# The experts of layer 1 as ring uses inside the passes of attention, the shared expert inside routing

### What is the reference?

```python
xn = _layernorm(x)
x = x + L1_attn(xn) + L1_ffn(xn)

def L1_ffn(x):        # 2048 tokens, 16 experts, the best 2 of each token, F = 176
    probs = softmax(x @ router_w + router_b)
    vals, idx = top_k(probs, 2);  vals = vals / (sum(vals) + 1e-9)
    pos = (cumsum(one_hot(idx)) * one_hot(idx)).sum(1) - 1      # place in the expert
    within = pos < C                                            # C = 320
    expert_inputs = zeros(16, C, 128).at[idx, clip(pos)].add(x_pair * within)
    expert_outputs = vmap(_mlp)(expert_inputs, w_gate, w_up, w_down)
    gathered = expert_outputs[idx, clip(pos)] * (vals * within)
    return x + _mlp(x, sw_gate, sw_up, sw_down) + sum over the 2 choices of gathered
# _mlp(h, wg, wu, wd) = silu(h @ wg) * (h @ wu) @ wd
# L1_attn: 16 heads of 64; scores = Sc - silu(Su), Su from term1 and a sigmoid lookahead,
# causal softmax, values, out @ W_out
```

### What does the change do?

The expert stage is gone. The shared expert's loads, products, tanh and gating are inside routing, between the links of VectorE's chain and ahead of the placement product on TensorE, with seven banks in turn. Scatter moves to GpSimd's program at the start of attention. Passes 4 to 19 each run one expert in six ring uses: et (transposes), eg0, eg1, eu1, eu0, ed. Weights and slot rows have two buffers each, loaded by SyncE up to two passes ahead. The gather follows the last store and writes into the storage of `xn_tok` and `xn2T`.

```diff
         route1(nc, keep, banks, m1, w1[0], sem, slots_in)
-        experts1(nc, keep, banks, m1, sem, slots_in, slots_out)
-        attention1(nc, keep, banks, w1, sem, slots_out, out)
+        attention1(nc, keep, banks, w1, m1, sem, slots_in, slots_out, out)
...
# route1, TensorE (ahead of pe.wait_ge(r1_cnt, 1) and the placement products)
+                def hidden(i):
+                    for c, (a, z) in enumerate(parts):
+                        for j, w in ((2 * c, wgate), (2 * c + 1, wup)):
...
+                            pe.matmul(bank_s(i, j)[0:z - a, :], w[:, a:z], xn2T[:, i, :], start=True, stop=True).then_inc(gu_mm, 1)
+                def down(i):
+                    pe.wait_ge(hid_up, 2 * i + 2)
...
+                hidden(0)
+                hidden(1)
+                down(0)
+                hidden(2)
+                down(1)
+                hidden(3)
+                down(2)
+                down(3)
...
# route1, VectorE: silu, gated and shared_out between the links
+                def best(k):
                     link(red(val[:, k, :], pr[:, :, :], AX.X, ALU.max))
                     link(tt(hit[:, :, :], pr[:, :, :], over_e(val[:, k, :]), ALU.is_equal))
+                    silu(k, 0)
...
+                shared_out(2)
+                shared_out(3)
                 dve.wait_ge(r1_pos, 1)
...
# attention1
+        PE_EXPERT = """G0 qu G1 U0 L3 G2 C0 qc ku U1 C1 vu v1 kc T01 v0 T21 U2 T00 L2 C2 T30 L0 T31 L1 T20 D T10 T11 et V
+            eg0 eg1 eu1 eu0 O ed""".split()
+        ACT_EXPERT = """G0 qu. G1 ... L1 T20 X11 T10 T11 et. V eg0. eg1. ed.""".split()
+        DVE_EXPERT = """G0 G1 qu. ... L1 L0 N10 N11 D eg0. eg1. eu1. eu0. O""".split()
+        E_FROM = 4
...
+                    e = u - E_FROM
+                    if 1 <= e <= E1:
+                        store(e - 1)
+                        if e + 1 < E1:
+                            expert_weights(e + 1)
+                            slots(e + 1)
...
# attention1, GpSimd
+                for k in range(TOPK):
+                    for t in range(NT):
+                        pool.indirect_dma_start(slots_in, ..., keep["xn_tok"][:, t, :], ...).then_inc(scatter_st, 16)
+                pool.wait_ge(scatter_st, 16 * TOPK * NT)
+                for j in range(2):
+                    pool.wait_ge(res_st[j], 16 * (E1 // 2))
                 for t in range(NT):
                     for k in range(TOPK):
-                        pool.indirect_dma_start(got[:, k, t, :], None, slots_out,
+                        pool.indirect_dma_start(got[k][:, t, :], None, slots_out,
...
# attention1, TensorE
+                def expert(u, o):
...
+                        pe.wait_ge(gate_ld[j], 2 * n + 32)
+                        pe.wait_ge(*emptied(u, "et"))
+                        a, z = parts[int(o[2])]
+                        w = wgate if o[1] == "g" else wup
+                        mm = pe.matmul(bank[0:z - a, 0:SPAN], w[:, j, a:z], xT[:, :], start=True, stop=True)
```

More of the change, by code:

```diff
@@ L775, in route1 @@
     router_w, router_b = m1[:2]
+    sw_gate, sw_up, sw_down = m1[5:]
     with ExitStack() as st:
@@ L793, in route1, with bank_s @@
         zeros = sb("zeros1", [P, SLOTS * D // P])
+        wgate, wup = (sb(n, [P, F1]) for n in ("wgate_s", "wup_s"))
+        wdown = sb("wdown_s", [P, 2, D])
+        hid = sb("hid_s", [P, 2, 2, S])
+        sh_ld, gu_mm, tanh_up, silu_up, hid_up, dn_mm, dn_up, own_up = (sem(n) for n in "sh_ld gu_mm tanh_up silu_up hid_up dn_mm dn_up own_up".split())
+        parts = ((0, P), (P, F1))
         x1_stats, x1_rstd, x1_rows, x1_T, x1_up, r1_ld, r1_const, r1_mm, r1_chain, r1_exp, r1_cnt, r1_pos, zero_st = (sem(n) for n in """x1_stats x1_rstd x1_rows x1_T x1_up r1_ld r1_const r1_mm r1_chain
             r1_exp r1_cnt r1_pos zero_st""".split())
-        logits, places = banks[4], banks[5]
+        logits, places = banks[4][:, 0:NT * E1], banks[4][:, NT * E1:2 * NT * E1]
+        SEVEN = [banks[n] for n in (0, 1, 2, 3, 5, 6, 7)]
+        def bank_s(i, j):
+            return SEVEN[(4 * i + j) % 7]
         with nc.Block() as block:
@@ L802, in _ @@
                 sp.dma_start(rb[:, :], router_b.partition_broadcast(P)).then_inc(r1_ld, 16)
+                sp.dma_start(wgate[:, :], sw_gate).then_inc(sh_ld, 16)
+                sp.dma_start(wup[:, :], sw_up).then_inc(sh_ld, 16)
+                sp.dma_start(wdown[:, 0, :], sw_down[0:P, :]).then_inc(sh_ld, 16)
+                sp.dma_start(wdown[0:FR, 1, :], sw_down[P:F1, :]).then_inc(sh_ld, 16)
                 load_qkv1(sp, keep, W_qkv, 0)
@@ L840, in _ @@
                 mm.then_inc(r1_mm, 1)
+                def hidden(i):
+                    for c, (a, z) in enumerate(parts):
+                        for j, w in ((2 * c, wgate), (2 * c + 1, wup)):
+                            before = 4 * i + j - 7
+                            if before >= 0:
+                                k, q = divmod(before, 4)
+                                if q == 2:
+                                    pe.wait_ge(dn_up, k + 1)
+                                elif q == 0:
+                                    pe.wait_ge(silu_up, 2 * k + 1)
+                                else:
+                                    pe.wait_ge(hid_up, 2 * k + (q + 1) // 2)
+                            pe.matmul(bank_s(i, j)[0:z - a, :], w[:, a:z], xn2T[:, i, :], start=True, stop=True).then_inc(gu_mm, 1)
+                def down(i):
+                    pe.wait_ge(hid_up, 2 * i + 2)
+                    for t in range(TB):
+                        o = bank_s(i, 2)[:, t * P:(t + 1) * P]
+                        pe.matmul(o, hid[:, i % 2, 0, t * P:(t + 1) * P], wdown[:, 0, :], start=True, stop=False)
+                        mm = pe.matmul(o, hid[0:FR, i % 2, 1, t * P:(t + 1) * P], wdown[0:FR, 1, :], start=False, stop=True)
+                    mm.then_inc(dn_mm, 1)
+                pe.wait_ge(sh_ld, 64)
+                hidden(0)
[6 more added lines that the diff above has]
+                down(3)
                 pe.wait_ge(r1_cnt, 1)
@@ L858, in _, with tanh_ @@
                     nc.scalar.activation(keep["x_hi"][:, b, :], banks[b][:, :], ACT.Identity).then_inc(x1_up, 1)
+                def tanh_(i, c):
+                    a, z = parts[c]
+                    if i >= 2:
+                        act.wait_ge(dn_mm, i - 1)
+                    act.wait_ge(gu_mm, 4 * i + 2 * c + 1)
+                    nc.scalar.activation(hid[0:z - a, i % 2, c, :], bank_s(i, 2 * c)[0:z - a, :], ACT.Tanh,
+                                         scale=0.5).then_inc(tanh_up, 1)
                 act.wait_ge(r1_chain, 3)
                 nc.scalar.activation(pr[:, :, :], lg[:, :, :], ACT.Exp).then_inc(r1_exp, 1)
+                for i in range(B):
+                    tanh_(i, 0)
+                    tanh_(i, 1)
                 act.wait_ge(keep["wqkv_ld"], 16 * len(KINDS))
@@ L891, in over_k, with silu, gated, shared_out @@
                     return a.unsqueeze(1).to_broadcast([P, TOPK, NT])
+                def silu(i, c):
+                    a, z = parts[c]
+                    v = hid[0:z - a, i % 2, c, :]
+                    dve.wait_ge(tanh_up, 2 * i + c + 1)
+                    nc.vector.scalar_tensor_tensor(out=v, in0=v, scalar=1.0, in1=bank_s(i, 2 * c)[0:z - a, :],
+                                                   op0=ALU.add, op1=ALU.mult).then_inc(silu_up, 1)
+                def gated(i, c):
+                    a, z = parts[c]
+                    v = hid[0:z - a, i % 2, c, :]
+                    dve.wait_ge(silu_up, 2 * i + c + 1)
+                    dve.wait_ge(gu_mm, 4 * i + 2 * c + 2)
+                    nc.vector.tensor_tensor(v, v, bank_s(i, 2 * c + 1)[0:z - a, :], ALU.mult).then_inc(hid_up, 1)
+                def shared_out(i):
+                    v = x_tok[:, TB * i:TB * i + TB, :].rearrange("p t d -> p (t d)")
+                    dve.wait_ge(dn_mm, i + 1)
+                    nc.vector.scalar_tensor_tensor(out=v, in0=bank_s(i, 2)[:, :], scalar=0.5, in1=v,
+                                                   op0=ALU.mult, op1=ALU.add).then_inc(dn_up, 1)
                 tt, red = nc.vector.tensor_tensor, nc.vector.tensor_reduce
+                dve.wait_ge(x1_rows, B)
+                tt(x_tok[:, :, :], x_tok[:, :, :], xn_tok[:, :, :], ALU.add).then_inc(own_up, 1)
+                dve.wait_ge(own_up, 1)
                 dve.wait_ge(r1_ld, 32)
@@ L904, in _ @@
                 link(tt(pr[:, :, :], pr[:, :, :], over_e(esum[:, :]), ALU.mult))
-                for k in range(TOPK):
+                def best(k):
                     link(red(val[:, k, :], pr[:, :, :], AX.X, ALU.max))
                     link(tt(hit[:, :, :], pr[:, :, :], over_e(val[:, k, :]), ALU.is_equal))
+                    silu(k, 0)
                     link(tt(hit[:, :, :], hit[:, :, :], over_t(rev[:, :]), ALU.mult))
+                    silu(k, 1)
                     link(red(first[:, k, :], hit[:, :, :], AX.X, ALU.max))
```

(172 more changed lines are left out.)

173 lines of the change are left out of this document (3 added, 170 removed).

### Where does the old version spend its time?

One profiled execution on the slowest core, in us unless ns is written; L12 is line 12 of the kernel. 1 busy time (PEld: TensorE's weight loads), 2 busy tenths in 40 slices (PEclk: granted clock), 3 DMA queues, 4 the chain that ended last, 5 costly groups with the idle time before them and its releaser, 6 DMA issues.

```text
span 1946.0 us, 25987 instructions
## 1 busy us (share of the span) xinstructions
PE 1572.9 (81%) x8234; PEld 956.9 (49%) x8234; DVE 1080.3 (56%) x3747; ACT 993.1 (51%) x2172; POOL 246.4 (13%) x230
## 2 busy tenths in 40 slices
PE   5779789788789475644598998989989989899896
PEld 4334334334334332222366666666666666666664
DVE  3665565665665631111265756756667666575664
ACT  1564554554554101111165766756667566576663
POOL 1213123123223460000250000000000000000000
PEclk9899899898898577666699999999999999999998
DMA  1000000000000110111110000000000000000000
GB/s 41 8 16 13 5 18 9 8 18 7 11 12 0 63 57 26 44 46 46 41 27 1 10 1 3 8 1 11 1 8 4 1 10 1 11 1 1 2 12 12
DMA packets 37746, 29.94 MB, mean 15 GB/s; under 512 B 4110, under 2 KB 35633, under 8 KB 37520
## 3 DMA queue, kind: packets, MB, share of 16 engines
q1 hardware_dynamic: 35600, 25.16, 4.2%
q0 software_dynamic: 2048, 3.52, 0.6%
HBM read 20.94 MB, written 8.40 MB: 15 GB/s over the span
## 4 chain that ended last, share of the span: by engine, by line
PE 32%; ACT 11%; DVE 6%; issue 3%; DVEq 0%
PE bank L1413 4%; PE bank L1346 4%; PE bank L1441 4%; PE bank L1432 4%; PE bank L1371 3%; ACT probT L1528 3%; PE bank L1338 3%; PE bank L1384 3%; ACT rows L1523 2%; PE bank L1452 2%; PE bank L1333 2%; ACT own_qc L1497 2%; PE bank L1421 2%; DVE rows L1608 1%; DVE rows L1616 1%
## 5 line engine op out<-in xcount | busy, mean ns | idle before, releaser
L1413 PE MATMUL bank<-look,term 128*128 128x512 f32 (+3 forms) x512 | 157.3, 440 | 1.1 <-DVE rows L1608 1.1
L1432 PE MATMUL bank<-ident,rows 128*128 128x128 f32 x640 | 118.5, 284 | 39.8 <-ACT probT L1528 39.5
L1608 DVE SCALAR_TENSOR_TENSOR rows<-rows,bank 128x512 f32<-128x512 f32 (+1 forms) x192 | 111.0, 592 | 71.0 <-ACT rows L1516 71.0
L1528 ACT ACTIVATE probT<-bank 128x128 f32<-128x128 f32 (+3 forms) x256 | 111.1, 434 | 72.6 <-PE bank L1432 66.5
L1523 ACT ACTIVATE rows<-rows,low 128x384 f32<-128x384 f32 (+3 forms) x256 | 143.3, 560 | 3.6 <-DVE low L1616 2.8
L432 PE MATMUL bank<-x,w 128*128 128x512 f32 x256 | 130.4, 646 | 12.7 <-ACT x L526 12.7
L707 DVE BATCH_NORM_STATS2 stats<-bank 128x6 f32<-128x128 f32 x256 | 56.9, 284 | 134.6 <-PE bank L415 134.6
L1516 ACT ACTIVATE rows<-bank 128x512 f32<-128x512 f32 (+1 forms) x192 | 94.1, 525 | 68.6 <-PE bank L1421 68.0
L1109 DVE SCALAR_TENSOR_TENSOR twice<-th,bank 128x321 f32<-128x321 f32 (+3 forms) x40 | 21.0, 526 | 180.1 <-ACT th L1071 180.1
L1616 DVE CUSTOM_DVE_ANT_0 rows<-rows,bank 128x384 f32<-128x384 f32 (+3 forms) x256 | 116.1, 480 | 5.3 <-DVE rows L1608 0.5
L539 ACT ACTIVATE h<-bank,par_ffn 128x512 f32<-128x512 f32 x128 | 88.0, 687 | 56.9 <-PE bank L432 56.6
(11 more groups left out here) (252 smaller groups left out, 3638.0 us busy)
## 6 DMA issues: line engine op xcount, KB each, us to landing
w<-in_L_attn_W SPq DMA_DIRECT2D x16, 256.0 KB, 2.7
wqkv<-in_L_attn_W_qkv SPq DMA_DIRECT2D x48, 64.0 KB
slots_in<-zeros SPq DMA_DIRECT2D x1, 2568.0 KB, 7.6
rows<-slots_in SPq DMA_DIRECT2D x8, 321.0 KB
slots_out<-res SPq DMA_DIRECT2D x8, 321.0 KB
wgate<-in_L_ffn_w_gate SPq DMA_DIRECT2D x8, 176.0 KB, 15.8
wup<-in_L_ffn_w_up SPq DMA_DIRECT2D x8, 176.0 KB, 3.3
x_tok<-in_L_attn_x SPq DMA_DIRECT2D x4, 256.0 KB, 3.9
```

Source lines behind the costliest of these rows:

```text
L1413: pe.matmul(su_bank[h][:, cols(I)], term[:, h, blk(I)], look[:, h, I, 0:(I + 1) * P], start=(I == ROUNDS[R][0]), stop=False)
L1432: mm = pe.transpose(turn[:, blk(K)], round_rows(u, ROUND_OF[I], h)[:, LEFT[I] + K * P:LEFT[I] + (K + 1) * P], ident[:, :])
L1528: nc.scalar.activation(probT[:, h, 0:I + 1, blk(I)], turn[:, 0:(I + 1) * P].rearrange("p (k i) -> p k i", i=P), ACT.Identity).then_inc(pt_ ...
L1608: nc.vector.scalar_tensor_tensor(out=v, in0=v, scalar=1.0, in1=su_bank[h][:, 0:WIDTH[R]], op0=ALU.add, op1=ALU.mult).then_inc(u_up, 1)
```

### How fast was the old version?

| | |
|---|---|
| time, median of 3 | 1943.81 us (1942.87 to 1945.69) |
| the profiled execution, own time | 1947.78 us |
| span of its profile | 1946.0 us, mean granted clock 0.908 |
| busy over the span | PE 81%, DVE 56%, ACT 51%, POOL 13% |
| granted clock in 40 slices | `9899899898898577666699999999999999999998` |
| TensorE busy, 1100 to 1300 us | 183.07 of 200 us |
| TensorE busy, 860 to 900 us | 17.31 of 40 us, clock 0.59 |

### What was expected?

It took attention as TensorE-bound (about 92% busy) and the 269 us expert stage as bound by no engine: 1943.8 - 249 + 62 = 1757 us, 8 in 10 between 1741 and 1779, chance of faster 0.98.

### Did it help?

Run time went down by 8.3%.

| | before | after |
|---|---|---|
| time, median | 1944.75 us | 1784.98 us (1782.16 to 1789.8) |
| ratio to before | | 0.917, 95% interval 0.9128 to 0.9212 |
| span of the profile, granted clock | 1946.0 us, 0.908 | 1785.6 us, 0.948 |
| first product of attention | 954.42 us | 708.35 us |
| passes 4 to 20, 17 of them | 512.5 us | 585.5 us |

A pass is taken from one output step of TensorE to the next, so the work of the 16 experts falls into 17 of them. The spans differ by 160.4 us: 246.1 us are gained ahead of attention, 73.0 us go to the 16 experts (4.6 us each) and 13.1 us to pass 21; the rest is less than one microsecond.

A forecast was written before the change was run, and what follows sets the result against it.

The forecast's parts named there:

- The main cause: Between routing and attention: the 269 us expert stage, bound by no engine, is removed, so attention starts 249 us earlier.
- waits for loads: Old expert stage: during its 269 us TensorE waits for loads, the scatter and, over the last 16.7 us, the final store.
- Routing ends near 705 us, 20 us later: Routing: the shared expert's products run on TensorE to 699 us, with placement and VectorE's last links behind; 20 us given back.
- 6 us a batch: Shared expert in routing: each of four uses, four 512-column and eight 128-column products, takes about 6 us on TensorE.
- Each expert costs 3.9 us of its pass: Passes 4 to 19: products, transposes and about 1.1 us of waiting, less waits saved, net 3.9 us an expert, 62 in all.
- The six down products: Expert's work in passes 4 to 19: six 128-column products take 1.5 us, priced from four that took 1.13 us.
- Scatter and gather end passes before they are needed: Passes of attention: scatter and gather finish passes ahead of their use, so no time was added for them.
- The sum: Whole kernel: 1943.8 less 249 ahead of attention plus 62 for the experts gives 1757 us.

### Why the forecast direction was right and the time too low

The kernel became 160 us faster (1785 us), where 1757 us was forecast, at most 1779. The main cause is that the serial stage of the experts, 269 us between routing and attention, is gone: it was held up by slot-row transfers on one DMA engine of 16, and its work now costs 23 us in routing, 73 us in the passes of attention and 13 us where GpSimd's mix blocks VectorE.

- *The main cause: a serial stage of 269 us gives way to 23 us more of routing and to the passes.* Right. The first product of attention came 246.1 us earlier, forecast 249. That no compute engine bounded the stage was right, but its bound was named only as "waits for loads". It was the slot rows: transfers of 107 partitions, which ran at 25 GB/s with a DMA share of 0.07, about one DMA engine of 16, some 26 of every 27.9 us. Cutting each such transfer into 96 and 11 partitions, with the old kernel otherwise untouched, took it from 1947.5 to 1826.3 us and its rounds of two experts from 27.9 to 11.6 us. So about 125 of the 246 us were the price of that shape, and the change gains them by hiding the transfers: the same cut in the changed kernel made no difference (1781.9 against 1785.0 us). It also means that the cut alone is worth three quarters of the whole gain, 121 of 160 us, and the rewrite some 40 us more (1826.3 against 1785.0). With the cut a stage of about 146 us was left, with TensorE busy for 95% in its rounds; that work is now in routing and in the passes.
- *Routing ends near 705 us, 20 us later.* 707.8, so 22.6 later. TensorE's products of the shared expert took 33.4 us (669.8 to 703.2) where 29 were forecast, and the links behind them 4.6 us for 6. The eight down products of a batch took 0.42 us each at full clock, 3.3 us, while the forecast of 6 us a batch leaves 1.8 for them; and over the last 3.3 us the granted clock was 0.58. Moving the shared expert alone into routing made the kernel slower, 1974.1 for 1947.5 us: beside the scatter it had been free, and the stage behind routing stayed 269 us long.
- *Each expert costs 3.9 us of its pass.* The first step that failed, a mis-sized term: 4.6 us, 73 us in all where 62 were forecast. (The forecast's own terms add up to 4.0 and not 3.9, some 2 us in all.) Gate, up and their waits took 3.2 us (forecast 3.4), and the transposes fitted into a wait. The six down products were priced at 1.5 us from the independent products of the output step; at 0.27 us each these would give 1.6. In pairs that add into the same columns, 128 rows and then 48, they took 0.39 us each, 2.3 us. The trace before already had this price: the same products in the old expert stage took 0.40 us each at full clock. With the three of 128 rows ahead of the three of 48, an order that computes something else and so shows only the price, they took 1.6 us and a pass 33.9 instead of 34.6.
- *Scatter and gather end passes before they are needed*, so they were priced at nothing. True, and the second step that failed: it asked when their results are wanted and not what they do to their neighbours. The mix behind the gather cost pass 21 13.1 us (43.2 for 30.0). Its three GpSimd operations of 3.6 to 4.5 us ran into masks and scalings on VectorE whose data lay in SBUF, and these ended only when a whole GpSimd operation did: 7.51 us for 0.69, then 4.46 for 0.35, and TensorE stood 10.3 us behind. In the old kernel the same mix, 11.6 us long, ran beside VectorE steps that read PSUM and cost its pass nothing (30.0 us); that was luck of position. Held until such a moment in the changed kernel, it cost next to nothing again (no pass behind the experts but the last over 30.7 us, 1773.7 us in all); cut into 48 pieces at the unlucky moment, it cost 0.6 us (1775.0 us in all). The Trainium skill ("SBUF — State Buffer", "Who interferes with whom") calls the port pair of the two engines an exclusive lock, kept for a whole instruction and wanted by VectorE only in its two-port modes or with two SBUF inputs; by that rule, the traces agree: masks with two SBUF inputs and scalings of 128 to 512 columns from SBUF to SBUF waited, steps with an operand in PSUM and one-column reciprocals (0.15 us) did not.
- *The sum.* 3 us in front of attention, 11 in the passes with an expert (the down products above all) and 13 from the mix make 27 of the 28 us of the miss. The 3 us lie within the scatter of single profiles: in four other builds with the same code up to there attention began at 702.8 to 706.1 us, against 708.35.

### What carries over to other kernels?

Before a serial stage is overlapped, ask what its rhythm is made of: here a constant round, a DMA share of one sixteenth and a queue that stood in issue meant transfers of a bad outer size, and cutting each in two gave three quarters of the gain of this rewrite. When work of GpSimd is moved, look at which VectorE steps it will run beside, and cut it small or start it at a run of steps that read PSUM. Take the price of a product from one of the same form; here the accumulating pairs of unequal row counts stood in the trace before, at 0.40 us and not 0.27.

### What was unexpected of the hardware?

- Alternating products of 128 and 48 rows into the same 128 columns took 0.39 us each at full clock, the same six in two runs of three 0.27 us. Which of the two, adding into the columns just written or changing the row count, costs the time stays open.
- The last pass of attention, in which TensorE has gaps, took between 30.0 and 36.7 us in the profiles of these kernels, with the mean granted clock over it at 0.94 for 30.0 us, 0.89 for 31.6, 0.79 for 32.8 and 0.67 for 36.7. Its steps are the same in all of them, so two profiles can differ by up to 6.7 us there whatever was changed.
- A weight load behind the slot transfers held SyncE for 13.25 us in its issue; with the transfers cut, the same issue took 0.42 us.
